# Narrow attention tiles: a bank of turned weights for each head, single score banks, scores in their own slot

## The chip, the cores and the metric

The kernel runs on the eight cores of one Trainium2 chip. Each core computes one batch of four whole (two cores share a batch, and the host takes half of the rows from each), and there is no traffic between the cores. The metric is the device time of the slowest core in microseconds, as the median of several runs.

## The reference

Two layers on x of shape 4 x 1024 x 128, in float32. What matters here is the first layer's attention with 8 heads of 64 columns, and that a small feed-forward part and the whole second layer stand beside it:

```
xn = layernorm(x);  t = xn * rsqrt(mean(xn*xn) + eps) * rms_w
gates = sigmoid(t @ w_gates)                 # one number per row and head
q, k, v = t @ wq, t @ wk, t @ wv             # 8 heads of 64
attn = softmax(causal(q @ k.T * 64**-0.5))   # 1024 x 1024 per head
x1 = x + sum_h((attn @ v) * gates) @ wo + ffn(xn)
ffn: r = sigmoid(xr @ W_r.T); out = r * (relu(xk @ W_k.T)**2 @ W_v.T)
y = layernorm(x1) -> projections, 4-tap convolutions, a gated delta rule
    in blocks of 32 rows, output product, and a binarised feed-forward
out = x1 + both parts of y
```

## The kernel before

Each engine has its own instruction list, written out by hand, and semaphores count what is done. Rows are worked in 8 tiles of 128; the heads go in pairs, so the attention is 32 pairs of work, p = 4 * tile + pair. Tile t attends to (t + 1) * 128 columns, so the work grows. Pairs 0 to 15 (tiles 0 to 3, up to 512 columns) are called narrow, pairs 16 to 31 wide (NARROW, `narrow(p)`).

The steps of a pair: `scores` (TensorE, L1472): for both heads q times K into PSUM, plus the causal mask (L1485, L1488). `maxima` (VectorE, L2087): the row maxima, negated, into nb (L2092). `exponentials` (ScalarE, L922): exp of each head's scores into Pbuf, with the row sums (L927). `turn_part` (TensorE, L1458): the weights are transposed 128 columns at a time into a PSUM bank (L1468). `copy_turned`: head 0's turned weights are copied to SBUF by VectorE (L1970, semaphore PTa_copied), head 1's by ScalarE (L918, PTb_copied). `weighted_values` (TensorE, L1492): V times the turned weights, into bank 5 (L1501).

TensorE walks through slots p = 0 to 33. In a slot stand, in this order: scores (see below); at a tile's start `turn_scales` of the tile before (L1519; it needs gsb, the gates over the row sums, L2075 of VectorE, made in `gate_scales` from all exponentials of the tile); turning head 1 of pair p-1; one slot after a tile's start `attention_out`, the product with wo (L1535), which needs OT (L2084); `extras(2p)`; the weighted values of pair p-1; turning head 0 of pair p; `extras(2p+1)`. The extras are pieces of other work, each at a fixed number k: the ffn's products (`hidden`, L994 and L999, k = 1 and 19), turning the second four tiles (`turn(1)`, L969 and L975, k = 5), values of these tiles (12, 14), their q and k (`project(1, pair)`, L1059, k = 25, 27, 29, 31), the binarised weights (L1070, k = 33, 35), and the front of layer two from k = 37 on (`f_xn` L1094 at 37, projections L1106 at 39 to 41, `f_gam` L1141 at 49, and so on).

VectorE's slot: gate_scales at a tile's start; maxima; `add_attention` one slot later; extras(2p); copy_turned of head 0; `scaled_rows` (OT) at a tile's start; extras(2p+1), where `place_k` (L1962) copies the projected k out of PSUM. ScalarE's slot: extras(2p-1); the scales' copy Rn (L935); copy_turned of pair p-1's head 1; both exponentials of pair p; extras(2p).

PSUM has 8 banks of 512 columns. In the narrow tiles a pair's heads have banks 0, 1 or 2, 3 by turns, so that pair p+1's scores can be made in slot p; both heads' turned weights go through bank 4, one after the other; bank 5 collects the weighted values; 6 and 7 serve the extras. In the wide tiles the scores of the two heads fill banks 0 to 3, and banks 4 and 7 hold turned weights, each for half of a head's blocks. Which slot makes whose scores is said by

```
def scores_in(p):
    return ([0] if p == 0 else []) + ([p] if not narrow(p) and p < NP else []) + ([p + 1] if narrow(p + 1) else [])
```

Of the kernel before, what the change touches and what calls it, by code (L numbers as in the profile page):

```python
# [22 lines left out]
def build(nc, A, out):  # L23
# [27 lines left out]
    with ExitStack() as ctx:  # L51
# [244 lines left out]
        def heads_banks(p, hh):  # L296
            return bank(2 * (p % 2) + hh) if narrow(p) else bank(2 * hh, 2)
# [20 lines left out]
        def turn_bank(part):  # L318
            return bank(7 if part else 4)
# [9 lines left out]

        def scores_in(p):  # L330
            return ([0] if p == 0 else []) + ([p] if not narrow(p) and p < NP else []) + ([p + 1] if narrow(p + 1) else [])
# [49 lines left out]
        def out_bank(tile):  # L381
            return bank(7 if tile < 3 else 6)
# [239 lines left out]
        def _(act):  # L622
# [290 lines left out]
            def copy_turned(p, part):  # L913
# [4 lines left out]
                act.activation(turned_weights(p, 1)[:, first * P:last * P], turn_bank(part)[:, 0:(last - first) * P],  # L918
# [36 lines left out]
        def _(pe):  # L955
# [8 lines left out]
            def turn(i):  # L964
# [9 lines left out]
                for t in range(4):  # L974
                    ins = pe.transpose(bank(7)[:, t * P:(t + 1) * P], tn[:, t, :], ident[:, :])  # L975
# [3 lines left out]
            def gates(i):  # L979
# [3 lines left out]
                for t in range(4):  # L983
                    ins = pe.matmul(bank(7 if i else 4)[:, t * H:(t + 1) * H], TT[:, (i * 4 + t) * P:(i * 4 + t + 1) * P],
                                    wg_sb[:, :], start=True, stop=True)
# [3 lines left out]
            def hidden(i):  # L989
# [8 lines left out]
                for t in range(4):  # L998
                    ins = pe.matmul(bank(7)[:, t * P:(t + 1) * P], xr[:, t * P:(t + 1) * P], w3T[:, 0, :],  # L999
# [4 lines left out]
            def values(i, t):  # L1004
# [6 lines left out]
                pe.matmul(bank(6 + t % 2 if i else 4 + t), TT[:, (i * 4 + t) * P:(i * 4 + t + 1) * P],  # L1011
# [31 lines left out]
            def project(half, pair):  # L1043
# [14 lines left out]
                for c, (weights, done) in enumerate(((wq_sb, "q_projected"), (wk_sb, "k_projected"))):  # L1058
                    pe.matmul(bank(at + c), weights[:, 2 * pair:2 * pair + 2, :].rearrange("p h e -> p (h e)"),  # L1059
# [398 lines left out]
            def turn_part(p, hh, part):  # L1458
                pe.wait_ge(S("exp_done"), 2 * p + hh + 1)
                if hh:  # L1460
                    pe.wait_ge(S("PTa_copied"), parts_before(p) + part + 1)
                elif part and narrow(p - 1):
                    pe.wait_ge(S("k_placed"), 2 * PAIRS)
                elif p:
                    pe.wait_ge(S("PTb_copied"), parts_before(p - 1) + part + 1)
                first, last = part_of(p, part)
                for j in range(first, last):
                    ins = pe.transpose(turn_bank(part)[:, (j - first) * P:(j - first + 1) * P], weights_of(p, hh)[:, j * P:(j + 1) * P], ident[:, :])  # L1468
# [770 lines left out]
```

## Time and profile before

| | us |
|---|---|
| median of 3 runs (367.2 to 367.54) | 367.48 |
| the profiled execution | 367.54 |
| its span on the slowest core, core 5 (first to last instruction) | 365.7 |
| spans of the eight cores | 358.5 to 365.7 |
| busy: TensorE, VectorE, ScalarE, GpSimd | 283.5, 234.9, 148.8, 83.3 |
| mean granted clock of TensorE, core 5 and core 3 | 0.874 and 0.890 |

The execution's time is 1.8 us more than its span: what lies ahead of the first and behind the last instruction. The chain that ended last is 55% TensorE, 31% VectorE, 7% ScalarE and 1% DMA. The granted clock is a share of 2.4 GHz: 0.50 is 1.2 GHz. "idle before" in a row is how long the engine stood still ahead of it and for whom. Slots begin on core 5 at 33.8 (slot 1), 42.9 (4), 100.1 (13), 116.7 (16), 133.1 (19) us.

### The profile page before, as it was taken

How to read it: one execution, taken by the hardware profiler on the slowest of the kernel's cores; microseconds unless marked ns; L12 is line 12 of the kernel's file. 1: busy time of each engine (PE TensorE's matmuls, PEld its weight loads, DVE VectorE, ACT ScalarE, POOL GpSimd, SP SyncE). 2: the span in 40 equal slices, each digit the busy share in tenths (PEclk: the TensorE clock that was granted, in tenths of full speed). 3: DMA queues.
4: the chain of work that ended last, by engine and by line, in shares of the span. 5: the costliest groups of instructions: out<-in, count | busy, mean ns of one | idle time of the engine just before them, and what ended most of it. 6: DMA issues, size and time to landing. Idle time of an engine off the chain costs nothing.

```text
span 365.7 us, 6780 instructions; the slowest of 8 cores (358.5 to 365.7 us)
## 1 busy us (share of the span) xinstructions
PE 283.5 (78%) x2647; PEld 205.3 (56%) x2647; DVE 234.9 (64%) x502; ACT 148.8 (41%) x332; POOL 83.3 (23%) x81
## 2 busy tenths in 40 slices
PE   0598789796898989878699998528768718996963
PEld 0345465463555765656487776515767516895952
DVE  2435734756454566886866669585999798544563
ACT  1224433434343665467534455409372620702011
POOL 1200300008410001815604005010747940000000
PEclk9999758789699999989989999876969975998695
DMA  5860000000000000000000000000000000000011
GB/s 128 174 66 1 2 1 0 2 0 2 0 0 2 3 1 2 0 2 0 2 0 4 3 2 2 0 2 0 0 1 2 4 0 0 3 2 2 2 31 30
DMA packets 9792, 4.34 MB, mean 12 GB/s; under 512 B 5024, under 2 KB 9504, under 8 KB 9760
## 3 DMA queue, kind: packets, MB, share of 16 engines
q1 hardware_dynamic: 9760, 3.89, 5.4%
q8 instruction: 22, 0.36, 0.4%
q14 instruction: 10, 0.08, 0.1%
HBM read 3.37 MB, written 0.52 MB: 11 GB/s over the span
## 4 chain that ended last, share of the span: by engine, by line
PE 55%; DVE 31%; ACT 7%; issue 5%; DMA 1%; SPq 0%; DVEq 0%; ACTq 0%
PE ps_all L1501 8%; PE ps_all L1468 8%; PE ps_all L1485 7%; PE ps_all L1217 6%; PE ps_all L1059 5%; DVE terms L1988 3%; DVE nb L2092 3%; DVE cy L1772 3%; PE ps_all L1299 2%; PE ps_all L1535 2%; DVE Tt L1992 2%; DVE gsb L2075 2%; PE ps_all L1134 2%; PE ps_all L1519 2%; PE ps_all L1174 2%
## 5 line engine op out<-in xcount | busy, mean ns | idle before, releaser
L2092 DVE TENSOR_REDUCE nb<-ps_all 128x1 f32<-128x128 f32 (+7 forms) x64 | 45.3, 750 | 21.3 <-PE ps_all L1488 21.2
L1501 PE MATMUL ps_all<-PT,V 128*64 128x128 f32 x576 | 43.8, 302 | 8.9 <-ACT PT L918 8.7
L1970 DVE COPY PT<-ps_all 128x384 f32<-128x384 f32 (+3 forms) x48 | 25.2, 553 | 38.6 <-PE ps_all L1468 38.5
L927 ACT ACTIVATE Pbuf<-ps_all,nb 128x128 f32<-128x128 f32 (+7 forms) x64 | 47.0, 745 | 4.6 <-DVE nb L2092 4.6
L1468 PE MATMUL ps_all<-ident,Pbuf 128*128 128x128 f32 x288 | 47.6, 295 | 1.2 <-ACT Pbuf L927 1.2
L1501 PEld LDWEIGHTS ps_all<-PT,V 128*64 128x64 f32 x576 | 35.7, 151 | 16.7 <-issue 15.7
L918 ACT ACTIVATE PT<-ps_all 128x384 f32<-128x384 f32 (+3 forms) x48 | 22.1, 489 | 53.5 <-PE ps_all L1468 53.3
L1485 PE MATMUL ps_all<-K,Qp 64*128 64x512 f32 (+3 forms) x192 | 41.6, 539 | 0.1
L1468 PEld LDWEIGHTS ps_all<-ident,Pbuf 128*128 128x128 f32 x288 | 33.4, 149 | 8.3 <-issue 5.1
L1485 PEld LDWEIGHTS ps_all<-K,Qp 64*128 64x128 f32 x192 | 16.6, 195 | 16.8 <-issue 15.5
L1299 PE MATMUL ps_all<-St,Qp 128*128 128x32 f32 x64 | 14.1, 307 | 12.6 <-ACT Qp L817 10.0
L1299 PEld LDWEIGHTS ps_all<-St,Qp 128*128 128x128 f32 x64 | 12.3, 236 | 16.4 <-ACT Qp L817 10.3
L1907 DVE TENSOR_TENSOR St<-ps_all,Bc 128x32 f32<-128x32 f32 x32 | 6.1, 190 | 16.8 <-PE ps_all L1299 16.4
L1988 DVE TENSOR_TENSOR terms<-Tt,Lt 128x2 f32<-128x2 f32 (+14 forms) x30 | 15.9, 530 | 0.7
L1772 DVE SCALAR_TENSOR_TENSOR cy<-qkv_in,conv_w,cy 128x512 f32<-128x512 f32 x12 | 13.7, 1184 | 4.1 <-ACT qkv_in L739 4.1
L1519 PE MATMUL ps_all<-ident,gsb 128*128 128x128 f32 x32 | 6.4, 334 | 12.3 <-DVE gsb L2075 12.2
L935 ACT ACTIVATE Rn<-ps_all 128x512 f32<-128x512 f32 x8 | 4.8, 599 | 26.2 <-PE ps_all L1519 26.2
L479 POOL TENSOR_TENSOR ce<-cy 128x512 f32<-128x512 f32 x2 | 2.1, 1040 | 57.1 <-ACT cy L649 57.1
L1217 PE MATMUL ps_all<-Rv,Tx 128*128 128x128 f32 (+1 forms) x64 | 9.4, 311 | 5.8 <-DVE Tx L1863 5.8
L927 ACT ACTIVATION_READ_ACCUMULATOR Pbuf<-ps_all,nb 128x1 f32 x64 | 13.5, 212 | 0.0
L1535 PE MATMUL ps_all<-wo_sb,xT_OT 128*128 128x128 f32 x64 | 10.1, 308 | 4.3 <-ACT gam L714 2.8
L1962 DVE COPY K<-ps_all 128x512 f32<-128x512 f32 x8 | 5.5, 692 | 12.2 <-PE ps_all L1059 12.2
(252 smaller groups left out, 551.9 us busy)
## 6 DMA issues: line engine op xcount, KB each, us to landing
X<-in_L_attn_tokens_dram SPq DMA_DIRECT2D x2, 256.0 KB, 3.8
hT<-in_L_ffn_w_dram SPq DMA_DIRECT2D x2, 256.0 KB, 5.6
kqT<-in_L_attn_wv_dram SPq DMA_DIRECT2D x1, 256.0 KB, 4.5
wq_sb<-in_L_attn_wq_dram SPq DMA_DIRECT2D x1, 256.0 KB, 5.2
wk_sb<-in_L_attn_wk_dram SPq DMA_DIRECT2D x1, 256.0 KB, 6.4
wo_sb<-in_L_attn_wo_dram SPq DMA_DIRECT2D x1, 256.0 KB, 6.1
Tt<-unit_dram SPq DMA_DIRECT2D x1, 256.0 KB, 9.0
out_dram<-res SPq DMA_DIRECT2D x1, 256.0 KB, 4.2
```

Source lines behind the costliest of these rows:

```text
L918: act.activation(turned_weights(p, 1)[:, first * P:last * P], turn_bank(part)[:, 0:(last - first) * P], ACT.Copy).then_inc(S("PTb_copied"), 1)
L927: act.activation(weights_of(p, hh)[:, 0:W], heads_banks(p, hh)[:, 0:W], ACT.Exp, bias=nb[:, u:u + 1], accum_out=rs[:, u:u + 1]).then_inc(S ...
L1059: pe.matmul(bank(at + c), weights[:, 2 * pair:2 * pair + 2, :].rearrange("p h e -> p (h e)"), TT[:, half * HALF:(half + 1) * HALF], start= ...
L1217: return pe.matmul(bank(at)[:, c:c + m], lhs[:, i, :], flat[:, i * n:i * n + m], start=True, stop=True)
L1299: pe.matmul(state_bank(s), Ax[:, n % NB, n // NB, :], St[:, state_before(s, n), :], start=True, stop=True).then_inc(S(f"AS{n}_done"), 1)
L1468: ins = pe.transpose(turn_bank(part)[:, (j - first) * P:(j - first + 1) * P], weights_of(p, hh)[:, j * P:(j + 1) * P], ident[:, :])
L1485: pe.matmul(heads_banks(p, hh)[:, c * 512:c * 512 + w], Qp[r, tile, pair, :], K[r, pair, c * 512:c * 512 + w], start=True, stop=c < tile // 4)
L1501: ins = pe.matmul(bank(5)[64 * hh:64 * hh + 64, pair * P:(pair + 1) * P], V[:, j, (2 * pair + hh) * E:(2 * pair + hh + 1) * E], turned_wei ...
L1772: v.scalar_tensor_tensor(row, qkv_in[:, i, k:k + CH * P], conv_w[:, i, k:k + 1], row, ALU.mult, ALU.add).then_inc(S(f"conv{i}_{k}"), 1)
L1970: v.tensor_copy(turned_weights(p, 0)[:, first * P:last * P], turn_bank(part)[:, 0:(last - first) * P]).then_inc(S("PTa_copied"), 1)
L1988: v.tensor_tensor(part, Tt[:, 0:i, :, 0:i].rearrange("p c b j -> p b c j"), Lt[:, 0:i, :, i].rearrange("p j b -> p b j").unsqueeze(2).to_b ...
L2092: v.tensor_reduce(nb[:, u:u + 1], heads_banks(p, hh)[:, 0:W], AX.X, ALU.max, negate=True).then_inc(S("max_ready"), 1)
```

## The change

Six things change, all in tables and orders; no arithmetic does.

- Narrow scores: head 0 in bank 0, head 1 in bank 2, for every pair (`heads_banks`). `scores_in` is gone: the scores and maxima of pair p stand in slot p, and wait for the exponentials of pair p-1.
- Narrow turned weights: head 0 in bank 4, head 1 in bank 7 (`turn_bank`). Turning waits for the copy of the same head of the pair before.
- What the extras had in bank 7, or in bank 7 beside bank 6, goes to bank 3.
- Scores(16), the first wide ones, wait until the q and k of all four pairs are placed (8 of each), where before they waited for pair 0's and each of the next three pairs for its own.
- On TensorE, in every slot, narrow and wide, extras(2p+1) comes ahead of turning head 0 of pair p.
- VectorE makes `maxima(p)` in slot p.

```
         def heads_banks(p, hh):
-            return bank(2 * (p % 2) + hh) if narrow(p) else bank(2 * hh, 2)
+            return bank(2 * hh) if narrow(p) else bank(2 * hh, 2)
...
-        def turn_bank(part):
-            return bank(7 if part else 4)
+        def turn_bank(p, hh, part):
+            return bank(7 if part or narrow(p) and hh else 4)
...
-        def scores_in(p):
-            return ([0] if p == 0 else []) + ([p] if not narrow(p) and p < NP else []) + ([p + 1] if narrow(p + 1) else [])
...
         def out_bank(tile):
-            return bank(7 if tile < 3 else 6)
+            return bank(3 if tile < 3 else 6)
...
-                    pe.matmul(bank(at + c), weights[:, 2 * pair:2 * pair + 2, :].rearrange("p h e -> p (h e)"),
+                    pe.matmul(bank((6, 3)[c] if half else at + c), weights[:, 2 * pair:2 * pair + 2, :].rearrange("p h e -> p (h e)"),
...
             def turn_part(p, hh, part):
                 pe.wait_ge(S("exp_done"), 2 * p + hh + 1)
-                if hh:
+                if narrow(p):
+                    pe.wait_ge(S("PTb_copied" if hh else "PTa_copied"), p)
+                elif hh:
                     pe.wait_ge(S("PTa_copied"), parts_before(p) + part + 1)
-                elif part and narrow(p - 1):
-                    pe.wait_ge(S("k_placed"), 2 * PAIRS)
-                elif p:
+                elif narrow(p - 1):
+                    pe.wait_ge(S("PTb_copied" if part else "PTa_copied"), p)
+                else:
                     pe.wait_ge(S("PTb_copied"), parts_before(p - 1) + part + 1)
...
             def scores(p):
                 tile, pair = p // PAIRS, p % PAIRS
-                if not narrow(p):
+                if p:
                     pe.wait_ge(S("exp_done"), 2 * p)
-                elif p >= 2:
-                    pe.wait_ge(S("exp_done"), 2 * (p - 1))
-                if tile == NARROW // PAIRS:
-                    pe.wait_ge(S("q_placed"), PAIRS + pair + 1)
-                    pe.wait_ge(S("k_placed"), PAIRS + pair + 1)
+                if p == NARROW:
+                    pe.wait_ge(S("q_placed"), 2 * PAIRS)
+                    pe.wait_ge(S("k_placed"), 2 * PAIRS)
...
             for p in range(SLOTS):
-                for those in scores_in(p):
-                    scores(those)
+                if p < NP:
+                    scores(p)
...
                 if 1 <= p <= NP:
                     weighted_values(p - 1)
+                extras(2 * p + 1)
                 if p < NP:
                     for part in range(parts(p)):
                         turn_part(p, 0, part)
-                extras(2 * p + 1)
...
-                for those in scores_in(p):
-                    maxima(those)
+                if p < NP:
+                    maxima(p)
```

How the instructions move, at three places of TensorE's list. The lines of the changed kernel are 1 to 4 lower than before. First the front, slots 0 and 1: the scores (into ps_all, out of K and Qp) with their masks, the turning (out of ident and Pbuf), and the ffn's products (cy, qk_n). Before:

```order
L1485 MATMUL ps_all<-K,Qp 128x128
L1488 MATMUL ps_all<-causal,identb 128x128 x2
L1485 MATMUL ps_all<-K,Qp 128x128 x2
L1488 MATMUL ps_all<-causal,identb 128x128 x2
L1468 MATMUL ps_all<-ident,Pbuf 128x128 [waits exp_done]
L994 MATMUL ps_all<-cy,qk_n 128x512 [waits V_even,xrk_ready]
L999 MATMUL ps_all<-qk_n,cy 128x128 [waits V_odd]
L999 MATMUL ps_all<-qk_n,cy 128x128 x3
L1485 MATMUL ps_all<-K,Qp 128x128 [waits exp_done]
```

And now:

```order
L1482 MATMUL ps_all<-K,Qp 128x128
L1485 MATMUL ps_all<-causal,identb 128x128 x2
L991 MATMUL ps_all<-cy,qk_n 128x512 [waits V_even,xrk_ready]
L996 MATMUL ps_all<-qk_n,cy 128x128 [waits V_odd]
L996 MATMUL ps_all<-qk_n,cy 128x128 x3
L1467 MATMUL ps_all<-ident,Pbuf 128x128 [waits PTa_copied,exp_done]
L1482 MATMUL ps_all<-K,Qp 128x128 [waits exp_done]
```

The second pair's scores have moved behind, and the ffn's products stand ahead of the first turning.

Second, the end of slot 15 and the start of slot 16: turning head 0 of pair 15, the last projection (TT with wq_sb and wk_sb), the first wide scores, the scales (gsb). Before:

```order
L1468 MATMUL ps_all<-ident,Pbuf 128x128 [waits PTb_copied,exp_done]
L1468 MATMUL ps_all<-ident,Pbuf 128x128 x3
L1059 MATMUL ps_all<-TT,wq_sb 128x512 [waits k_placed,q_placed]
L1059 MATMUL ps_all<-TT,wk_sb 128x512
L1485 MATMUL ps_all<-K,Qp 128x512 [waits k_placed,q_placed,exp_done]
L1485 MATMUL ps_all<-K,Qp 128x512
L1485 MATMUL ps_all<-K,Qp 128x128 x2
L1488 MATMUL ps_all<-causal,identb 128x128 x2
L1519 MATMUL ps_all<-ident,gsb 128x128 [waits q_placed,gs_ready]
```

And now:

```order
L1056 MATMUL ps_all<-TT,wq_sb 128x512 [waits k_placed,q_placed]
L1056 MATMUL ps_all<-TT,wk_sb 128x512
L1467 MATMUL ps_all<-ident,Pbuf 128x128 [waits PTa_copied,exp_done]
L1467 MATMUL ps_all<-ident,Pbuf 128x128 x3
L1482 MATMUL ps_all<-K,Qp 128x512 [waits k_placed,q_placed,exp_done]
L1482 MATMUL ps_all<-K,Qp 128x512
L1482 MATMUL ps_all<-K,Qp 128x128 x2
L1485 MATMUL ps_all<-causal,identb 128x128 x2
L1516 MATMUL ps_all<-ident,gsb 128x128 [waits q_placed,gs_ready]
```

Projection and turning have changed places. On VectorE the order is as before: copy of the turned weights, then place_k.

Third, the end of slot 24, in the wide tiles, where the odd step is the product of laG. Before:

```order
L1468 MATMUL ps_all<-ident,Pbuf 128x128 [waits PTb_copied,exp_done]
L1468 MATMUL ps_all<-ident,Pbuf 128x128 x3
L1468 MATMUL ps_all<-ident,Pbuf 128x128 [waits PTb_copied,exp_done]
L1468 MATMUL ps_all<-ident,Pbuf 128x128 x2
L1141 MATMUL ps_all<-laG,masks 128x512 [waits tok_copied,log_decays_ready]
```

And now:

```order
L1138 MATMUL ps_all<-laG,masks 128x512 [waits tok_copied,log_decays_ready]
L1467 MATMUL ps_all<-ident,Pbuf 128x128 [waits PTb_copied,exp_done]
L1467 MATMUL ps_all<-ident,Pbuf 128x128 x3
L1467 MATMUL ps_all<-ident,Pbuf 128x128 [waits PTb_copied,exp_done]
L1467 MATMUL ps_all<-ident,Pbuf 128x128 x2
```

The same exchange stands in slots 16 to 29 wherever an odd step of TensorE's is there.

## Rows read from the trace of the kernel before

**Rows 1.** The page's first line: spans of the cores
```profile
span 365.7 us, 6780 instructions; the slowest of 8 cores (358.5 to 365.7 us)
```

**Rows 2.** Waits, 34 to 121 us: us in total, times, longest
```profile
PE ps_all L1519 <- DVE gsb L2075: 7.4, 3, 4.4
...
PE ps_all L1501 <- ACT PT L918: 6.0, 9, 0.8
```

**Rows 3.** Timeline, slot 2: start us, us, engine, line, tiles, [idle before]
```profile
35.74 0.49 PE L1485 MATMUL ps_all<-K,Qp 64*128 64x128 f32 x4
...
36.44 0.49 DVE L2092 TENSOR_REDUCE nb<-ps_all 128x1 f32<-128x128 f32 x2 [0.29 <-PE ps_all L1488]
...
36.80 0.36 ACT L927 ACTIVATE Pbuf<-ps_all,nb 128x128 f32<-128x128 f32 x1
```

**Rows 4.** Timeline, the front, slots 0 and 1
```profile
30.23 0.75 DVE L1646 SCALAR_TENSOR_TENSOR cy<-xT_OT,mu,ce 128x512 f32<-128x512 f32 x1
...
31.81 0.33 PE L1468 MATMUL ps_all<-ident,Pbuf 128*128 128x128 f32 x1 [0.95 <-ACT Pbuf L927]
...
31.98 1.03 PE L994 MATMUL ps_all<-cy,qk_n 128*128 128x512 f32 x2
...
33.83 0.49 PE L1485 MATMUL ps_all<-K,Qp 64*128 64x128 f32 x4
```

**Rows 5.** Timeline, slot 4: TensorE turns the scales of tile 0
```profile
45.09 1.12 PE L1519 MATMUL ps_all<-ident,gsb 128*128 128x128 f32 x4 [1.30 <-DVE gsb L2075]
```

**Rows 6.** Timeline, slot 7: VectorE's maxima of the next pair
```profile
64.50 1.01 DVE L2092 TENSOR_REDUCE nb<-ps_all 128x1 f32<-128x384 f32 x2
```

**Rows 7.** Timeline, slot 13: scores and the product with wo
```profile
100.07 1.13 PE L1485 MATMUL ps_all<-K,Qp 64*128 64x512 f32 x4
...
101.70 1.06 PE L1535 MATMUL ps_all<-wo_sb,xT_OT 128*128 128x128 f32 x8
```

**Rows 8.** Timeline, end of slot 15 and start of slot 16
```profile
114.36 0.66 PE L1468 MATMUL ps_all<-ident,Pbuf 128*128 128x128 f32 x4
...
114.85 1.02 PE L1059 MATMUL ps_all<-TT,wq_sb 128*128 128x512 f32 x2
115.12 0.69 DVE L1970 COPY PT<-ps_all 128x512 f32<-128x512 f32 x1 [2.33 <-PE ps_all L1468]
...
116.67 1.35 PE L1485 MATMUL ps_all<-K,Qp 64*128 64x512 f32 x8
116.77 0.69 DVE L1962 COPY K<-ps_all 128x512 f32<-128x512 f32 x1 [0.96 <-PE ps_all L1059]
...
118.36 0.66 PE L1519 MATMUL ps_all<-ident,gsb 128*128 128x128 f32 x4
```

**Rows 9.** Timeline, end of slot 18: turning pair 18, turning xn
```profile
131.64 0.76 PE L1468 MATMUL ps_all<-ident,Pbuf 128*128 128x128 f32 x5
...
132.54 0.66 PE L1094 MATMUL ps_all<-ident,xn 128*128 128x128 f32 x4
```

**Rows 10.** Timeline, slots 24 and 25: laG, product with wo
```profile
174.14 1.02 PE L1141 MATMUL ps_all<-laG,masks 128*128 128x512 f32 x2
...
180.64 1.49 PE L1535 MATMUL ps_all<-wo_sb,xT_OT 128*128 128x128 f32 x8 [2.79 <-ACT gam L714]
```

**Rows 11.** Timeline, slot 20: the scales of tile 4
```profile
138.69 0.69 DVE L2075 TENSOR_TENSOR gsb<-rinv,G 128x512 f32<-128x512 f32 x1
...
140.18 0.61 PE L1519 MATMUL ps_all<-ident,gsb 128*128 128x128 f32 x4
```

**Rows 12.** Windows, 46 to 50 us: busy by engine, granted clock, DMA
```profile
46.00:50.00 4.00, 3.43 (x17) 3.06 (x16) 0.00 (x0) 1.68 (x6) 0.00 (x0) 0.50 0.01 2
```

**Rows 13.** Timeline of core 3, the same two places
```profile
36.51 0.66 PE L975 MATMUL ps_all<-ident,tok 128*128 128x128 f32 x4 [0.26 <-DVE tok L1629]
...
111.84 0.66 PE L1519 MATMUL ps_all<-ident,gsb 128*128 128x128 f32 x4
```

**Rows 14.** Timeline of core 5, turning the second four tiles
```profile
39.09 1.12 PE L975 MATMUL ps_all<-ident,tok 128*128 128x128 f32 x4
```

More of the change, by code:

```diff
@@ L917, in copy_turned @@
                 first, last = part_of(p, part)
-                act.activation(turned_weights(p, 1)[:, first * P:last * P], turn_bank(part)[:, 0:(last - first) * P],
+                act.activation(turned_weights(p, 1)[:, first * P:last * P], turn_bank(p, 1, part)[:, 0:(last - first) * P],
                                ACT.Copy).then_inc(S("PTb_copied"), 1)
@@ L974, in turn @@
                 for t in range(4):
-                    ins = pe.transpose(bank(7)[:, t * P:(t + 1) * P], tn[:, t, :], ident[:, :])
+                    ins = pe.transpose(bank(3 if i else 7)[:, t * P:(t + 1) * P], tn[:, t, :], ident[:, :])
                 ins.then_inc(S("tn_turned"), 1)
@@ L983, in gates @@
                 for t in range(4):
-                    ins = pe.matmul(bank(7 if i else 4)[:, t * H:(t + 1) * H], TT[:, (i * 4 + t) * P:(i * 4 + t + 1) * P],
+                    ins = pe.matmul(bank(3 if i else 4)[:, t * H:(t + 1) * H], TT[:, (i * 4 + t) * P:(i * 4 + t + 1) * P],
                                     wg_sb[:, :], start=True, stop=True)
@@ L998, in hidden @@
                 for t in range(4):
-                    ins = pe.matmul(bank(7)[:, t * P:(t + 1) * P], xr[:, t * P:(t + 1) * P], w3T[:, 0, :],
+                    ins = pe.matmul(bank(3)[:, t * P:(t + 1) * P], xr[:, t * P:(t + 1) * P], w3T[:, 0, :],
                                     start=True, stop=True)
@@ L1010, in values @@
                     pe.wait_ge(S("V_odd" if t % 2 else "V_even"), 2 * i + 1)
-                pe.matmul(bank(6 + t % 2 if i else 4 + t), TT[:, (i * 4 + t) * P:(i * 4 + t + 1) * P],
+                pe.matmul(bank((3 if t % 2 else 6) if i else 4 + t), TT[:, (i * 4 + t) * P:(i * 4 + t + 1) * P],
                           wv_sb[:, :, :].rearrange("p h e -> p (h e)"), start=True, stop=True).then_inc(S("v_done"), 1)
@@ L1467, in turn_part @@
                 for j in range(first, last):
-                    ins = pe.transpose(turn_bank(part)[:, (j - first) * P:(j - first + 1) * P], weights_of(p, hh)[:, j * P:(j + 1) * P], ident[:, :])
+                    ins = pe.transpose(turn_bank(p, hh, part)[:, (j - first) * P:(j - first + 1) * P], weights_of(p, hh)[:, j * P:(j + 1) * P], ident[:, :])
                 ins.then_inc(S("PT_turned"), 1)
@@ L1959, in place_k @@
                 nth = half * PAIRS + pair
-                at = 2 * (nth % 2) if half == 0 else 6
                 v.wait_ge(S("k_projected"), nth + 1)
-                v.tensor_copy(K[:, pair, half * HALF:(half + 1) * HALF], bank(at + 1)).then_inc(S("k_placed"), 1)
+                v.tensor_copy(K[:, pair, half * HALF:(half + 1) * HALF], bank(3 if half else 2 * (nth % 2) + 1)).then_inc(S("k_placed"), 1)
             def copy_turned(p, part):
@@ L1969, in copy_turned @@
                 first, last = part_of(p, part)
-                v.tensor_copy(turned_weights(p, 0)[:, first * P:last * P], turn_bank(part)[:, 0:(last - first) * P]).then_inc(S("PTa_copied"), 1)
+                v.tensor_copy(turned_weights(p, 0)[:, first * P:last * P], turn_bank(p, 0, part)[:, 0:(last - first) * P]).then_inc(S("PTa_copied"), 1)
             def solve_start(s, p):
```

8 lines of the change are left out of this document (4 added, 4 removed).

## The prediction, made before the changed kernel ran

> **What bounds the kernel now.** The time of the whole is 367.5 us and the span of the slowest core 365.7 us, with the cores between 358.5 and 365.7 [rows 1]. I read the chain of waits first: it lies on TensorE for most of the attention and crosses to VectorE at a few places, never to a DMA. Then the waits of the narrow tiles (34 to 121 us): TensorE stands still there 7.4 us for gsb, the scales that VectorE makes once a tile, and 6.0 us, at most 0.8 at a time, between turning head 1's weights and multiplying them with V, while ScalarE copies them [rows 2]. No row names VectorE's copy of the turned weights (PTa) or the bank of turned weights as what TensorE waits for. So the two waits that the own banks take away are worth nothing that I can find, and the sum is made of what moves. I count in slots: slot p holds the second half of pair p-1 and the first half of pair p; slot 16 is the first wide one.
>
> **A steady narrow slot.** In the slot that starts at 35.74 TensorE makes the next pair's scores, VectorE takes the maxima 0.70 us later, and ScalarE starts the slot's own first exponential 1.06 us after the start, since its copy of turned weights stands before it [rows 3]. After the change that exponential needs maxima of the same slot. The first one ends a quarter us after 36.44 (half of the 0.49 for two), that is 0.95 us into the slot, and the exponential starts at 1.06: hidden. With 512 columns the maximum is longer, but so are the four transposes and the copy. What costs nothing here is covered by the chain transpose, copy on ScalarE; the cover is gone where VectorE is late with the maxima, or where another engine waits for what VectorE does behind a moved step.
>
> **The front, -1.1 us.** Before, both first pairs' scores are made and then TensorE stands 0.95 us until it can turn head 0 at 31.81; the ffn's products (L994, L999) follow and slot 1 starts at 33.83 [rows 4]. Now only pair 0's scores come first, and the ffn's products, which need the mixed input that VectorE ends at 30.98, run while the exponential is made. From about 31.04 the products take 1.85 us (33.83 - 31.98), the transpose 0.16: slot 1 starts at 33.05 instead of 33.83, 0.8 early. Slot 2 then puts the eight turns of the second four tiles ahead of turning pair 2's head 0; they wait for VectorE's xn, which keeps its place behind the maxima, so that by my estimate 0.2 is given back. In slot 3 a 128-column pair stands where a 256-column one stood, and slot 4 starts about 0.95 early. The wait for gsb that ends at 45.09 (1.30 us) [rows 5] is over when VectorE has done its list, about 1.1 early. I take -1.1; bounds 0 (all given back to the waits) and -1.6.
>
> **Slots 4 to 12, 0 us.** Each slot has one pair's scores as before, one pair later. In slot 7 VectorE is full: the two maxima start at 64.50 and take 1.01 us [rows 6]. They are now pair 7's own and the exponentials wait for them, ending some 0.2 us after the point at which TensorE wants to go on, and against that they are a third narrower. Slot 11 makes 384 columns in place of 512. Both signs, a few tenths: taken as 0, bounds -0.4 and +0.3.
>
> **The scores that were ahead, +1.2 us.** Slot 15 had none; now pair 15's are made there. The row at 100.07 prices them [rows 7]: 1.13 us for four matmuls of 512 columns, whose ends overlap what follows, and two short masks behind them, 1.2 in all. Bounds 1.0 and 1.4.
>
> **Slot 13, +0.4 us.** The first projection now comes before turning head 0. VectorE's three steps, each 0.6 to 0.7 (copy, OT, place k), then all lie behind slot 13's start, and TensorE's product with wo, which needs the last of them, started 1.63 us after the slot (101.70 - 100.07) [rows 7]. It can now start at 0.1 + 0.61 + 0.61 + 0.69 + 0.05 = 2.06 us. Bounds 0 and 0.6.
>
> **Slot 16, +1.4 us.** The last projection now stands ahead of turning head 0 of pair 15, and scores(16) waits for all placed q and k. Before, VectorE copied at 115.12 behind the transposes of 114.36 and placed k at 116.77, while scores(16), which needed one pair only, started at 116.67; TensorE turned the scales at 118.36 [rows 8]. Now the four transposes end the slot at T, like the projection did. VectorE copies from T + 0.25 on (115.12 - 114.85, the next matmul's start being their end), places k from T + 0.86 to T + 1.55, and the scores start at T + 1.6 in place of T + 0.05. They take 1.5 (1.35 and two masks, whose ends overlap), so the scales are turned at T + 3.1; before it was T + 1.7. The rise of 1.4 is on the path, with nothing of TensorE's to fill it. Bounds 0.8 and 1.8.
>
> **Slots 18 and 24, +0.9 us each.** In the wide tiles the odd step comes ahead of turning too. In slot 18 TensorE turned pair 18 (131.64, 0.76) while VectorE ended xn, then turned xn at 132.54, and then made the next scores [rows 9]. Now it waits for xn first, and the 0.65 us of transposes come behind; VectorE's copies and moments are also some 0.25 later, since slot 17's weights are turned before. In slot 24 the product of laG (1.02 us for two, 0.9 apart) starts at 174.14, behind the transposes. VectorE's copy of those, OT, the squares, ScalarE's gam and TensorE's product at 180.64, for which it stood 2.79 us, are one chain [rows 10]: the copy starts 0.9 later, and so does everything behind. Bounds 0.4 and 1.2 each.
>
> **Slots 20 and 28, +0.2 us each.** The scales end at 139.38 (138.69 + 0.69), and TensorE turns them at 140.18 [rows 11]; with the matmul of slot 19's odd step (L1106) ahead of the transposes VectorE's list ends 0.9 later, at 140.3. Slot 28 has the same shape. Bounds 0 and 0.4. In the other slots the moved step finds its input ready, and VectorE has a gap longer than the shift.
>
> The sum: -1.1 + 0 + 1.2 + 0.4 + 1.4 + 0.9 + 0.9 + 0.2 + 0.2 = +4.1. Two small gains stand against it: ScalarE gets the projections 0.7 earlier, and GpSimd then starts its convolution earlier and shares less time with VectorE's; I take -0.3 (an estimate: half of the 0.66 of the transposes it goes ahead of [rows 9]; bounds 0 and -0.6). Together +3.8, against the profiled execution's own 367.54, which is within 0.1 of the median: **371.3 us**.
>
> **The rivals.**
> *The clock falls once more.* TensorE's granted clock was 0.50 from 46 to 50 us, behind the waits of slot 4 [rows 12]. If the new stand-still of 1.6 us in slot 16 does the same, two or three us of work run at 1.2 instead of 2.4 GHz and half their time is added: 371.3 + 1.5 = 372.8, and with a second such place 374. The Trainium skill, TensorE: Matmul & The Clock Gate, "A second HAM failure mode: psum-queue depth-cycling", says that short idle gaps between groups of matmuls that cycle through PSUM banks bring the clock down again and again; by that rule single score banks would also cost in every narrow slot, and the 1.5 would be the least. The trace agrees so far as that clock of 0.50 goes. Against it: 1.6 us is short beside the waits of the front, which came in a row.
> *The clock is kind (not slower).* Core 3 turned the second four tiles at 36.51 and core 5 at 39.09, 2.6 us apart; at the scales of slot 16 they were 111.84 and 118.36, 6.5 apart [rows 8, 13, 14]. The 3.9 between are stretches of low clock that only the slow cores have. The front moves by a us against them. If the slowest cores lose these stretches, the time is 371.3 - 3.9 = 367.4. It decides only where every slow core escapes, since the slowest sets the time.
> *The order costs nothing.* If the moved steps are covered after all (slots 13 to 28 at 0) and the own banks' freedom eats the rest, front and added scores cancel: 367.6. Against it: the chain of waits runs through just these steps of VectorE.
> *The change doesn't free the banks.* Turning still waits for the copy of the pair before; this is so, but it changes no term.
>
> **The numbers.** The sum 0.63 (its own range 369.8 to 372.8), the clock falling 0.14 (372.8 to 374.5), the kind clock 0.13, no cost 0.10. Of the last two, which both lie near the time before, 0.11 falls below by over 0.2% (0.7 us, about what can be told from no change), 0.08 within, 0.04 above. Faster 0.11, same 0.08, slower 0.81. The range, 367.2 to 374.2, leaves out about a tenth on either side.
>
> **What would show it.** After the change: no wait of 0.95 us in the front; slot 4's scales about 1.1 us early; a wait of TensorE of about 1.6 us for K placed ahead of the first wide scores; the product with wo in slot 13 waiting for VectorE; xn turned ahead of pair 18's weights; the wait for gam in slot 25 near 3.7 instead of 2.8. It is wrong if the first wide scores start without such a wait, if waits for maxima (TensorE on ScalarE's Pbuf) appear in most narrow slots, or if the slowest core has more or fewer stretches at the low clock than before.

## The result, and the profile after

The changed kernel took **372.51 us** (median of 4 runs, 372.26 to 372.97), the kernel before 367.51 beside it on the same chip. The ratio is 1.0129, with a 95% interval of 1.0098 to 1.016: slower by 5.0 us, where the forecast was 371.3, + 3.8. The profiled execution took 372.97 us. An execution in which the cores of one die took over 1% longer than those of the other, at a lower granted clock, is left out of the times below. The page's first line of after, which answers to [rows 1]:

```profile
span 371.1 us, 6778 instructions; the slowest of 8 cores (366.3 to 371.1 us)
```

The slowest core is now core 4, and every row of after here is of core 4 unless another is named. The groups of instructions, of the page of after (line, engine, operation, tiles, count | busy us, mean ns | idle time ahead of them and what ended most of it):

```profile
L1467 PE MATMUL ps_all<-ident,Pbuf 128*128 128x128 f32 x288 | 46.4, 291 | 1.3 <-ACT Pbuf L924 1.3
...
L1482 PE MATMUL ps_all<-K,Qp 64*128 64x512 f32 (+3 forms) x192 | 41.9, 542 | 1.7 <-DVE K L1958 1.5
```

L1467 turns the weights and L1482 makes the scores. In the whole kernel TensorE waits 1.3 us for exponentials ahead of turning, so scores that are made in their own slot do not stop it pair by pair; and the scores have one large wait, 1.5 us for a K that VectorE places (L1958). The same in the list of waits from 34 to 121 us, which answers to [rows 2] (us in total, times, longest):

```profile
PE ps_all L1516 <- DVE gsb L2071: 6.0, 3, 4.4
PE ps_all L1498 <- ACT PT L915: 5.2, 8, 0.8
PE ps_all L1482 <- DVE K L1958: 1.5, 1, 1.5
...
PE ps_all L1532 <- DVE K L1958: 0.3, 1, 0.3
PE ps_all L1467 <- ACT Pbuf L924: 0.2, 1, 0.2
```

The two waits that stood there before are a little shorter, and the two for K are new. Now the places, in order of time, from the timeline of TensorE (start us, us, line, tiles, count, [idle before <- releaser]). Slots 0, 1 and 4, which answer to [rows 4, 5]:

```profile
30.39 1.13 PE L991 MATMUL ps_all<-cy,qk_n 128*128 128x512 f32 x2 [0.81 <-DVE cy L1643]
...
32.25 0.27 PE L1467 MATMUL ps_all<-ident,Pbuf 128*128 128x128 f32 x1
32.45 0.49 PE L1482 MATMUL ps_all<-K,Qp 64*128 64x128 f32 x4
...
43.67 1.11 PE L1516 MATMUL ps_all<-ident,gsb 128*128 128x128 f32 x4 [0.26 <-DVE gsb L2071]
```

The wait of 0.95 for the first exponential is gone and the ffn's products stand in its place. They start behind a wait of their own, 0.81 for the mixed input (cy), which the prediction had priced: slot 1 starts 0.7 early, measured from the front's projections. And the wait for gsb in slot 4 is 0.26 instead of 1.30. Slots 13, 15 and 16, which answer to [rows 7, 8]:

```profile
100.69 1.16 PE L1532 MATMUL ps_all<-wo_sb,xT_OT 128*128 128x128 f32 x8 [0.33 <-DVE K L1958]
...
111.16 1.13 PE L1482 MATMUL ps_all<-K,Qp 64*128 64x512 f32 x4
111.33 0.69 DVE L1966 COPY PT<-ps_all 128x512 f32<-128x512 f32 x1 [3.52 <-PE ps_all L1467]
...
112.34 0.61 PE L1467 MATMUL ps_all<-ident,Pbuf 128*128 128x128 f32 x4
...
114.81 1.13 PE L1056 MATMUL ps_all<-TT,wq_sb 128*128 128x512 f32 x2
115.77 1.02 PE L1056 MATMUL ps_all<-TT,wk_sb 128*128 128x512 f32 x2
116.63 0.60 PE L1467 MATMUL ps_all<-ident,Pbuf 128*128 128x128 f32 x4
118.77 1.35 PE L1482 MATMUL ps_all<-K,Qp 64*128 64x512 f32 x8 [1.54 <-DVE K L1958]
120.05 0.28 PE L1485 MATMUL ps_all<-causal,identb 128*128 128x128 bf16 x2
120.18 0.61 PE L1516 MATMUL ps_all<-ident,gsb 128*128 128x128 f32 x4
```

The scores at 111.16 are the ones that were made a slot ahead before. They stand between turning head 0 and turning head 1 (112.34), and VectorE's copy of head 0 is over at 112.02, before head 1 is due. The four transposes end the slot at about 117.2, and then TensorE stands for 1.54 us. VectorE in that stretch:

```profile
117.34 0.69 DVE L1966 COPY PT<-ps_all 128x512 f32<-128x512 f32 x1 [3.52 <-PE ps_all L1467]
117.95 0.68 DVE L1958 COPY K<-ps_all 128x512 f32<-128x512 f32 x1
```

It copies the turned weights first, because its list says so, and K lies behind that copy though it was ready earlier. Slots 18, 24 and 25, which answer to [rows 9, 10]:

```profile
134.32 0.66 PE L1091 MATMUL ps_all<-ident,xn 128*128 128x128 f32 x4 [0.81 <-DVE xn L1741]
134.81 0.71 PE L1467 MATMUL ps_all<-ident,Pbuf 128*128 128x128 f32 x5
...
175.25 1.12 PE L1138 MATMUL ps_all<-laG,masks 128*128 128x512 f32 x2
176.21 0.93 PE L1467 MATMUL ps_all<-ident,Pbuf 128*128 128x128 f32 x7
...
183.77 1.65 PE L1532 MATMUL ps_all<-wo_sb,xT_OT 128*128 128x128 f32 x6 [3.94 <-ACT gam L711]
```

Last the windows of core 4 and then of core 3, the last row of each from the product with wo in slot 25 to the scales of tile 6 (busy by engine PE, PEld, DVE, ACT, POOL, then the granted clock, the DMA share and GB/s). The first row is the stretch with the wait of 1.54, the next two the stretch with the wait of 3.94 and what follows it:

```profile
117.00:123.00 6.00, 3.62 (x37) 2.59 (x34) 3.65 (x6) 2.18 (x5) 0.00 (x0) 1.00 0.00 0
...
180.00:185.00 5.00, 1.23 (x6) 1.23 (x6) 4.63 (x5) 2.23 (x6) 1.90 (x2) 0.83 0.00 0
185.00:190.00 5.00, 5.00 (x37) 4.45 (x37) 2.35 (x7) 1.56 (x4) 1.29 (x2) 0.50 0.00 0
183.77:206.85 23.08, 22.84 (x214) 17.50 (x214) 13.99 (x26) 9.63 (x20) 6.79 (x7) 0.86 0.01 1
```

```profile
185.00:190.00 5.00, 5.00 (x50) 4.50 (x49) 2.43 (x8) 1.52 (x5) 1.04 (x1) 0.83 0.00 0
183.52:205.11 21.59, 21.35 (x214) 16.17 (x214) 13.98 (x26) 9.62 (x20) 6.79 (x7) 0.93 0.01 2
```

Both cores are busy all five microseconds from 185 on. Core 4 ran 37 products there at a clock of 0.50 (1.2 GHz), core 3 ran 50 at 0.83, which is both levels mixed. Over the whole stretch both made the same 214 products, core 4 in 23.08 us at a mean clock of 0.86 and core 3 in 21.59 at 0.93.

**Where the 5.4 us of the two profiled executions went.** I lay core 4 of after on core 5 of before at the front's projections (26.12 and 26.76 us) and read how much later each mark is:

| up to | later than before, us | step | forecast |
|---|---|---|---|
| scales of tile 0, slot 4 | -0.78 | front -0.78 | -1.1 |
| scales of tile 2, slot 12 | -0.93 | slots 4 to 12 -0.15 | 0 |
| product with wo, slot 13 | -0.37 | +0.56 | +0.4 |
| scales of tile 3, slot 16 | +2.46 | slots 15 and 16 +2.83 | +1.2 and +1.4 |
| product with wo, slot 21 | +3.22 | slots 18 and 20 +0.76 | +0.9 and +0.2 |
| scales of tile 5, slot 24 | +2.57 | -0.65 | -0.3 |
| product with wo, slot 25 | +3.77 | +1.20 | +0.9 |
| scales of tile 6, slot 28 | +5.42 | +1.65 | +0.2 |
| product with wo, slot 33 | +6.20 | +0.78 | 0 |

Less the 0.64 by which core 4 starts ahead, 5.56 is left, and 5.4 is the difference of the spans. The first seven steps come to 3.77, and their forecast with the -0.3 was 3.6. Part of this agreement is luck: single steps missed by -0.35 to +0.32 and cancel. The last two come to 2.4 where 0.2 was forecast, and core 3 has almost nothing of them. Core 3 still ends at 370.3 us, only 0.8 before core 4, since behind slot 33 it takes 129.9 us and core 4 takes 128.1; why is not taken apart here.

### The profile page after: what moved, and what is told of

Read it like the earlier page. It is cut to its first block, busy times and chain, and to the rows that moved or that the text cites. A ratio compares the mean times of both kernels' runs of the same rounds, so it can differ in the third digit from the quotient of the medians.

```text
span 371.1 us, 6778 instructions; the slowest of 8 cores (366.3 to 371.1 us)
## 1 busy us (share of the span) xinstructions
PE 285.1 (77%) x2647; PEld 206.6 (56%) x2647; DVE 234.1 (63%) x502; ACT 148.8 (40%) x332; POOL 82.8 (22%) x81
## 4 chain that ended last, share of the span: by engine, by line
PE 55%; DVE 30%; ACT 7%; issue 5%; DMA 1%; SPq 0%; DVEq 0%; ACTq 0%
PE ps_all L1498 9%; PE ps_all L1467 7%; PE ps_all L1482 6%; PE ps_all L1214 5%; PE ps_all L1056 5%; DVE terms L1984 3%; PE ps_all L1532 3%; DVE cy L1769 3%; PE ps_all L1296 2%; DVE nb L2088 2%; DVE Tt L1988 2%; DVE gsb L2071 2%; PE ps_all L1516 2%; PE ps_all L1131 2%; DVE PT L1966 2%
## 5 line engine op out<-in xcount | busy, mean ns | idle before, releaser
L1467 PE MATMUL ps_all<-ident,Pbuf 128*128 128x128 f32 x288 | 46.4, 291 | 1.3 <-ACT Pbuf L924 1.3
L1482 PE MATMUL ps_all<-K,Qp 64*128 64x512 f32 (+3 forms) x192 | 41.9, 542 | 1.7 <-DVE K L1958 1.5
L1467 PEld LDWEIGHTS ps_all<-ident,Pbuf 128*128 128x128 f32 x288 | 34.5, 149 | 8.6 <-issue 5.4
L1482 PEld LDWEIGHTS ps_all<-K,Qp 64*128 64x128 f32 x192 | 16.9, 198 | 15.2 <-issue 14.5
L1532 PE MATMUL ps_all<-wo_sb,xT_OT 128*128 128x128 f32 x64 | 11.0, 326 | 5.8 <-ACT gam L711 3.9
L1532 PEld LDWEIGHTS ps_all<-wo_sb,xT_OT 128*128 128x128 f32 x64 | 9.8, 234 | 6.9 <-ACT gam L711 4.2
```

The source lines that it names most:

```text
L1467: ins = pe.transpose(turn_bank(p, hh, part)[:, (j - first) * P:(j - first + 1) * P], weights_of(p, hh)[:, j * P:(j + 1) * P], ident[:, :])
L1482: pe.matmul(heads_banks(p, hh)[:, c * 512:c * 512 + w], Qp[r, tile, pair, :], K[r, pair, c * 512:c * 512 + w], start=True, stop=c < tile // 4)
L1532: ins = pe.matmul(out_bank(tile)[:, 0:P], OT[:, pair * P:(pair + 1) * P], wo_sb[:, pair, :], start=(pair == 0), stop=(pair == PAIRS - 1))
```

## The experiments

Each kernel ran beside the kernel before on the same chip (367.4 to 367.9 there in every set). For the differences from the changed kernel I take its 372.5, which comes from another set; its own interval is 1.1 us to either side, so a difference of a microsecond between two medians is weak by itself, and the times between marks in the traces decide. The list that decides nearly all of them is the order in a slot of TensorE, where the changed kernel has the odd step ahead of turning head 0:

```
extras(2 * p + 1)
if p < NP:
    for part in range(parts(p)):
        turn_part(p, 0, part)
```

**wide_back**: the odd step behind the turning again from slot 16 on.

```
-                extras(2 * p + 1)
+                ahead = p < NARROW
+                if ahead:
+                    extras(2 * p + 1)
...
+                if not ahead:
+                    extras(2 * p + 1)
```

> The changed kernel with the odd step back behind turning head 0 in the wide slots (16 and on), the narrow part as changed. My theory (the order of TensorE's list costs the time, where VectorE or a later step waits behind it): the terms of slots 18, 20, 24 and 28 go, 2.2 us, and with them the longer wait for gam and the low clock behind it, up to 1.5 more: 368.8 to 370.3, against 372.5 for the change. Rival (single score banks and maxima in their own slot cost it, in the narrow tiles; the wide order is harmless): 372.5.

Measured: 370.92 us (370.72 to 371.09), ratio 1.0087 [1.0071, 1.0102]; 1.6 below the changed kernel, where 2.2 to 3.7 was expected: a miss. In its trace the waits for xn and for the longer gam are gone, and against core 4 of after, slots 18 to 20 give back 0.73 and slot 24 gives back 1.2, as the terms say. But from the product with wo in slot 21 to the scales of tile 5 it takes 2.0 us longer, for two reasons. 0.65 is the gain that the new order had brought there (below, the term of GpSimd); the expectation left it out. The other 1.35 is low clock: four of its cores, the slowest among them, take 23.5 us for this stretch and the other four 22.1 (core 4, 160 to 169: clock 0.62, where core 4 of after has 1.00). The kernel before shows the same 23.5 on its core 6.

**slot24_back**: the same with `ahead = p != 24`.

> The changed kernel with the odd step back behind turning head 0 in slot 24 alone. My theory: the wait for gam returns from 3.9 to about 2.8 us, worth 0.9 to 1.2, and if the stretch of low clock behind it also shortens, 1 to 1.5 more: 370.0 to 371.6. If the low clock there has another cause: 371.4. Rival (narrow tiles): 372.5.

Measured: 371.35 us (371.06 to 371.94), ratio 1.0095 [1.0079, 1.0111]: 1.2 below the changed kernel. The wait for gam is 2.78 again. The term of slot 24 is on the path at its full size.

**slot18_back**: `ahead = p != 18`.

> The changed kernel, with slot 18's odd step (turning xn) behind the turning of pair 18's weights as before. My theory (the term of 0.9 us, of which the trace shows a wait of 0.81 for xn): 371.4 to 371.8, with no wait of TensorE for xn over 0.3. The rival, that the wait for xn is made good by slot 20's scales: no change, 372.5.

Measured: 371.48 us (370.7 to 372.04), ratio 1.011 [1.0089, 1.0131]: 1.0 below, within what the theory gave. There is no wait for xn. By the marks it is worth 0.54: from the scales of tile 3 to those of tile 4 it takes 21.95 us on the cores, in the changed kernel 22.49. The rest of the 1.0 is not accounted for.

**before_ahead**: the kernel before (its banks, its scores one pair ahead), with the odd step ahead in all slots.

> The kernel before with only the order changed: the odd step ahead of turning head 0 in every slot; score banks and turned banks as before, scores one pair ahead. My theory: front -0.8, slot 13 +0.4, slot 16 +0.75 (gsb later, no wait for all placed k), slots 18 to 28 +2.2, low clock 0 to +1.5: 370 to 371.6. Rival (banks and own slot cost it): 367.5 or, with the front's gain, 366.7.

Measured: 373.63 us (372.41 to 373.92, three executions), ratio 1.0152 [1.013, 1.0175]: a miss, slower than the changed kernel itself. The trace of its core 2 shows a wait that no other kernel has:

```profile
112.78 0.63 PE L1468 MATMUL ps_all<-ident,Pbuf 128*128 128x128 f32 x4 [0.94 <-DVE PT L1974]
```

In slot 15 head 0's and head 1's weights are turned one behind the other with no scores between, since those were made a slot ahead, and both heads use one bank: head 1 waits 0.94 us for VectorE's copy of head 0. Own banks would free it, and so do scores in their own slot: in the changed kernel they stand between the two turnings, and head 1's starts 0.32 us after the copy's end (112.34, 111.33 + 0.69). On all its cores and in every narrow slot head 1 is turned at least 0.08 us after that end, and the turning that did wait here starts 0.15 after it. Head 0 is turned at least 0.5 us after ScalarE's copy for the pair before. So with its scores where they are, the changed kernel's second bank takes away no wait of even 0.1 us. Much of the other surplus is clock: 122 to 126 us ran at 0.57, and TensorE's marks move by 1.57 there.

**before_slot0**: the kernel before, with the odd step (the ffn's products) ahead in slot 0 alone.

> The kernel before with the odd step (the ffn's products) ahead of turning head 0 in slot 0 alone. My theory: the 0.95 us wait of TensorE at 31.8 us is filled with the products, slot 1 starts 0.8 early, and the scales of tile 0 too: 366.7, 366.3 to 367.1 unless the clock's stretches move. If the front's gain is lost at the next wait: 367.5.

Measured: 367.34 us (366.78 to 368.12, 12 runs) against 367.87, ratio 0.9989 [0.9977, 1.0]. The products now start where TensorE stood:

```profile
30.54 1.12 PE L994 MATMUL ps_all<-cy,qk_n 128*128 128x512 f32 x2 [0.17 <-DVE cy L1650]
```

From slot 4 on every mark of its core 4 is 0.7 to 0.8 earlier than on core 2 of before, up to 330 us. Behind that the two cores' stretches of low clock differ, and the spans end at 365.2 and 365.3. Half a microsecond of it shows in the median, with an interval that just reaches no change. It is the one run that came out below the kernel before.

**narrow_back**: the changed kernel, odd step ahead only for `p >= NARROW`.

> The changed kernel, with the odd step behind the turning again in the narrow slots (0 to 15) and ahead of it in the wide ones. My theory: the front's gain goes (scales of slot 4 some 0.8 us later than after the change), the product with wo in slot 13 no longer waits for VectorE (-0.4), and the first wide scores no longer wait 1.5 us for K (their wait under 0.3), since VectorE places K behind a projection made early: in sum +0.8 - 0.4 - 0.9 (the 1.4 less the time of TensorE's turning that stands ahead again) = -0.5, so 371.4 to 372.4. The rival, that the order in the narrow slots costs nothing or gains all along: 373.0 or more.

Measured: 371.08 us (369.22 to 371.6), ratio 1.0094 [1.0069, 1.0119], 0.3 below what was expected. On its slowest core, core 6, TensorE waits 1.59 us for the first exponential, the product with wo in slot 13 doesn't wait, and the wait of slot 16's first scores for K is 0.88, not under 0.3: a part of that wait is not the order's. The next ones separate the two.

**only0**: the changed kernel, odd step ahead in slot 0 alone.

> The changed kernel (own banks, own slot for the scores), with the odd step ahead of the turning in slot 0 alone. My theory: what is left is the front's gain (-0.8) and the scores that were ahead (+1.2, slot 15), so the kernel before + 0.4: 367.7 to 368.6. The rival, that the own banks and single score banks cost by themselves (waits of TensorE for maxima, a clock that falls between groups of matmuls): 370 or more.

Measured: 369.71 us (368.97 to 370.69, four of eight executions; 370.33 over all eight), ratio 1.0067 [1.0041, 1.0092]: 1.1 us over the theory's upper end. In the profiled one two cores have spans of 367.6 and 367.4, the other six 360.3 to 362.4. On core 2, against core 2 of before, the marks show slot 15's scores at +1.29 (forecast 1.2) and one more step:

```profile
117.08 1.35 PE L1482 MATMUL ps_all<-K,Qp 64*128 64x512 f32 x8 [0.88 <-DVE K L1962]
...
118.48 0.61 PE L1516 MATMUL ps_all<-ident,gsb 128*128 128x128 f32 x4
```

So the first wide scores wait for K with the old order too, and that costs 0.66. Its marks move by another 2.0 us in the stretch of low clock from 180 on, below.

**before_waitk**: the kernel before, with this wait alone.

```
                 if tile == NARROW // PAIRS:
-                    pe.wait_ge(S("q_placed"), PAIRS + pair + 1)
-                    pe.wait_ge(S("k_placed"), PAIRS + pair + 1)
+                    pe.wait_ge(S("q_placed"), 2 * PAIRS)
+                    pe.wait_ge(S("k_placed"), 2 * PAIRS)
```

> The kernel before, where the first wide scores wait for all placed q and k, as after the change, and nothing else is changed. My theory, that this wait alone is worth what only0 showed: a wait of TensorE of 0.88 us for K ahead of the scores, the scales 0.66 later, so the kernel before + 0.5 to + 0.8. The rival, that it has a cost only together with the moved scores of pair 15: the kernel before, within 0.2.

Measured: 368.00 us against 367.64, ratio 1.0019 [0.9998, 1.0041]. The rows are those of only0:

```profile
117.59 1.35 PE L1485 MATMUL ps_all<-K,Qp 64*128 64x512 f32 x8 [0.88 <-DVE K L1962]
...
119.00 0.61 PE L1519 MATMUL ps_all<-ident,gsb 128*128 128x128 f32 x4
```

The scales are turned 0.66 later than before at this step. The median's + 0.4 and the ratio's + 0.7 fit it; the interval doesn't quite exclude nothing, the marks in the trace do.

**place_first**: the changed kernel, VectorE's list in slot 15 with the placing of K ahead of its copy of the turned weights.

```
+                if p == NARROW - 1:
+                    extras(2 * p + 1)
...
-                extras(2 * p + 1)
+                if p != NARROW - 1:
+                    extras(2 * p + 1)
```

> The changed kernel, with VectorE placing the last K in slot 15 ahead of its copy of the turned weights instead of behind it. My theory, that slot 16's wait for K placed is on the path: the first wide scores wait about 0.9 us instead of 1.54, and the time falls by 0.3 to 0.7 us, to 371.8 to 372.2. The rival, that the later copy of the turned weights takes the place of that wait (product with V or turning late): no change, 372.5.

Measured: 370.87 us (370.59 to 371.37), ratio 1.0098 [1.0077, 1.0119]: 1.6 below the changed kernel, more than was expected.

```profile
118.81 1.35 PE L1482 MATMUL ps_all<-K,Qp 64*128 64x512 f32 x8 [0.44 <-DVE K L1958]
...
120.21 0.60 PE L1516 MATMUL ps_all<-ident,gsb 128*128 128x128 f32 x4
```

The wait fell from 1.54 to 0.44 and the scales come 1.1 earlier by the marks. The wait is on the path, one for one. The remaining half microsecond I put down to the clock, as the stretch behind 183 us is long on none of its cores; that is argued, not shown.

**split_wait**: why is there a wait for all K at all? The own bank for head 1 is bank 7, so the second half's K product moved to bank 3, and bank 3 holds the last 128 columns of head 1's wide scores. Only these have to wait:

```
                 if p == NARROW:
-                    pe.wait_ge(S("q_placed"), 2 * PAIRS)
-                    pe.wait_ge(S("k_placed"), 2 * PAIRS)
+                    pe.wait_ge(S("q_placed"), PAIRS + 1)
+                    pe.wait_ge(S("k_placed"), PAIRS + 1)
...
                     for hh in range(2):
+                        if p == NARROW and c and hh:
+                            pe.wait_ge(S("q_placed"), 2 * PAIRS)
+                            pe.wait_ge(S("k_placed"), 2 * PAIRS)
```

> The changed kernel, where the first wide scores wait for pair 0's K alone, and only their last 128 columns, which go to the bank that the last K product lies in, wait until VectorE has placed it. My theory: the wait of 1.54 us moves behind four matmuls of 1.3 us in all, and the scales, which VectorE ends at 119.46, are turned at about 119.5 instead of 120.18: -0.6 us, 371.5 to 372.1. The rival, that what is behind (the maxima and VectorE's list) sets slot 17's start: no change, 372.5.

Measured: 371.57 us (370.46 to 371.91), ratio 1.0108 [1.0084, 1.0132]: 0.9 below the changed kernel. TensorE of core 6 (scores are L1485 in this kernel):

```profile
115.05 1.12 PE L1056 MATMUL ps_all<-TT,wq_sb 128*128 128x512 f32 x2
...
117.40 1.34 PE L1485 MATMUL ps_all<-K,Qp 64*128 64x512 f32 x6
...
119.01 0.69 DVE L2074 TENSOR_TENSOR gsb<-rinv,G 128x512 f32<-128x512 f32 x1
119.01 0.46 PE L1485 MATMUL ps_all<-K,Qp 64*128 64x128 f32 x2 [0.27 <-DVE K L1961]
...
119.75 0.66 PE L1519 MATMUL ps_all<-ident,gsb 128*128 128x128 f32 x4
```

From the projection to the scales it takes 4.70 us (119.75 - 115.05), in the changed kernel 5.37 (120.18 - 114.81): 0.67 of the 1.54 come back, since after that VectorE's gsb is the later one (119.01 + 0.69).

**only0_split**: both together, own banks and own slot with the old order (but for slot 0) and the split wait.

> only0 (own banks, own slot, odd step ahead in slot 0 alone) with the first wide scores waiting for all placed K only ahead of their last 128 columns. My theory: the wait of 0.88 goes, the scales of slot 16 come 0.6 earlier than in only0, and the run is at only0 - 0.6, 369.4 to 370.0; what is left over the kernel before is slot 15's scores less the front's gain, and stretches of low clock. The rival, that they cost nothing there: 370.3.

Measured: 367.94 us against 367.64 (10 executions), ratio 1.0002 [0.9981, 1.0022]: the time of the kernel before, and 1.8 below only0 where 0.6 was expected: a miss. The split wait gives back 0.66 by the marks (17.94 us from the product with wo in slot 13 to the scales of tile 3, in only0 18.60). For the rest, both have two cores with a long stretch behind 180 us, but in only0_split these two are cores that had gained elsewhere. From the scales of tile 2 to those of tile 3 it takes 27.26 us, before 25.97: the 1.29 more are slot 15's scores alone. So with the wait split the banks and the slot of the scores cost these 1.3, and slot 0's gain of 0.8 stands against them. What the changed kernel has beyond that is the unsplit wait (0.66), the odd step ahead of turning from slot 1 on, and stretches of low clock.

**before_24ahead**: the kernel before with slot 24's odd step alone ahead, made to see whether the longer wait for gam brings the low clock behind it.

> The kernel before, with the odd step (the product of laG) ahead of turning in slot 24 alone. My theory: the wait for gam goes from 2.79 to 3.9 us and the kernel before + 1.1 to + 1.4. The rival, that the longer wait also brings a long stretch of low clock at 180 to 190 us: + 2.5 or more.

Measured: 370.74 us (369.94 to 371.2), ratio 1.0081 [1.0062, 1.0099]: + 3.1, where the wait alone gives + 1.2. This one went to the rival, though not on every core. On cores 1, 4 and 7 the marks move by + 1.2 at slot 25 and by next to nothing behind it; on the other five there is a long stretch. Core 5:

```profile
181.84 2.07 PE L1535 MATMUL ps_all<-wo_sb,xT_OT 128*128 128x128 f32 x8 [3.94 <-ACT gam L714]
```

```profile
185.00:190.00 5.00, 5.00 (x41) 4.55 (x39) 2.56 (x5) 0.07 (x1) 0.00 (x0) 0.68 0.00 0
```

and core 1 in the same window, at full clock:

```profile
185.00:190.00 5.00, 5.00 (x44) 3.69 (x39) 2.31 (x5) 0.21 (x1) 0.00 (x0) 1.00 0.00 0
```

**The stretch behind slot 25, over all kernels.** The time from the product with wo in slot 25 to the scales of tile 6 in slot 28 holds the same work in all kernels and hardly a wait. It shows three lengths, and the granted clock goes with them: 19.8 us at a mean of 1.00, 21.2 to 21.7 at 0.92 or 0.93, 22.3 to 23.1 at 0.86 to 0.88. Where it is long, the product with wo in slot 33 is in 12 of 15 cores 0.7 to 0.9 late as well. Each core of one profiled execution gives one value (from the timelines; eight cores a kernel):

| kernel | wait for gam | us to the scales of tile 6 | cores with 22.2 or more |
|---|---|---|---|
| before, before_slot0, before_waitk | 2.8 | 21.2 to 21.4 | 0 of 24 |
| wide_back, slot24_back | 2.8 | 21.2 to 21.7 | 0 of 16 |
| only0, only0_split | 2.8 | 19.8, 21.2 or 22.6 | 4 of 16 |
| before_24ahead | 3.9 | 21.3 or 22.3 to 22.8 | 5 of 8 |
| changed kernel | 3.9 | 21.5 or 22.8 to 23.1 | 4 of 8 |
| narrow_back, place_first, split_wait | 3.9 | 21.5 to 21.7 | 0 of 24 |
| slot18_back, before_ahead | 3.9 | 21.5 to 21.7, 22.6, 23.1 | 2 of 16 |

Of the 56 cores with the long wait 11 have the long stretch, of the 56 with the short wait 4. The long wait goes with it more often, but it is neither enough for it nor needed. The cores of one execution are not independent trials, so these counts are weak. The long stretch was in the changed kernel's slowest core, and there it is 1.4 and 0.8 of the 5.4; the other 0.3 of slot 28's step is the order (21.7 us against 21.4 before, at the same clock).

## Why the prediction came out right, and where it did not

The direction, and that TensorE would wait for VectorE at just these places, came out as said; the time was 1.2 above the sum, inside the range.

- **Steady slots at nothing.** Held: TensorE waits 0.2 us for Pbuf between 34 and 121 us, and slots 4 to 12 moved by -0.15. Only0_split has single score banks and scores in their own slot all through, and with slot 0's gain in it takes the time of before.
- **The front, -1.1.** -0.8 on core 4, -0.9 by slot 12. Before_slot0 shows that 0.8 of it is the ffn's products in the idle time, by itself.
- **The scores that were ahead, +1.2.** +1.29 in only0.
- **Slot 13, +0.4.** +0.56, with the wait of 0.33 for K. Gone in narrow_back.
- **Slot 16, +1.4.** Slots 15 and 16 together measured 2.83 against 2.6. The wait of 1.6 for K came as 1.54. The prediction named both reasons, the moved projection and the wait for all placed K, and did not divide the price: 0.66 comes from the wait, which before_waitk shows with nothing moved, and the order adds the rest. It did not ask either what the wait was for; it is the price of the own bank.
- **Slots 18 and 24, +0.9 each.** Slot 24 measured +1.2 and was worth 1.2 by itself; slot 18's and 20's terms were 0.76 together against 1.1, of which slot 18 is 0.54 by the marks of slot18_back.
- **GpSimd earlier, -0.3.** -0.65 between slots 21 and 24, just past the bound of -0.6. The mechanism held. In slot 21 GpSimd starts its second multiplication (sq) 3.24 us after the slot's start in place of 3.90, and VectorE's two convolution steps beside it take 2.49 us in place of 3.13. All cores of the kernels with the new order in slots 19 to 23 have 2.5 there, before_ahead with the old banks among them; all cores of the others have 3.1, wide_back among them. The rows before (slot 21 starts at 145.45) and after (148.03):

```profile
149.35 1.04 POOL L516 TENSOR_TENSOR sq<-qkv_in,conv_w 128x512 f32<-128x512 f32 x1
149.47 3.13 DVE L1772 SCALAR_TENSOR_TENSOR cy<-qkv_in,conv_w,cy 128x512 f32<-128x512 f32 x2
```

```profile
151.27 1.04 POOL L513 TENSOR_TENSOR sq<-qkv_in,conv_w 128x512 f32<-128x512 f32 x1
...
152.06 2.49 DVE L1769 SCALAR_TENSOR_TENSOR cy<-qkv_in,conv_w,cy 128x512 f32<-128x512 f32 x2
```

- **The own banks at nothing.** Right that they free nothing, by the rows at 111.33 and 112.34; the wait of 0.94 in before_ahead needs the scores a slot ahead as well. But they are not free: they bring the wait for all placed K, 0.66.
- **The clock.** This is the step that failed. The likeliest case had none of it, and the rival put it behind the new wait in slot 16, where the granted clock stayed 1.00 from 117 to 123 us. It came behind slot 25 instead, at + 2.2 us on the slowest core, somewhat over the 1.5 of the rival, and more of the low clock on the slowest core (0.867 against 0.874) was one of the prediction's own signs of being wrong. The rival's rule would have cost in the narrow slots too. Only0_split's 1.0002 shows no such cost, and the mean granted clock of the eight cores from slot 1 to slot 16 is 0.84 before, 0.84 in only0_split with single score banks, and 0.82 in before_ahead with the old ones. The Trainium skill, TensorE: Matmul & The Clock Gate, "A second HAM failure mode: psum-queue depth-cycling", tells of a kernel where short idle gaps between groups of matmuls that cycle through PSUM banks bring the clock down again and again; for single score banks no run here shows that. What makes a core's stretch long or short stays open: neither the wait in front of it nor the bank layout decides it alone.

## What to carry to other kernels

A bank given to one tenant is taken from another: ask first whether any row waits for the bank (here none did), then look for the wait that the displaced one brings (here one line, 0.66 us), and put it ahead of the one product that needs it. Moving work ahead on one engine pays only where that engine stood idle, as in slot 0; elsewhere ask which engine's list is fed by what it is moved past, and whether a chain ends there. And with stretches of low clock of some 2 us that come and go by the core, single terms are read from marks in the trace, since a median of the slowest core holds both.

## What the hardware showed that was not expected

- Stretches of low clock stand at the same places of the program in kernel after kernel, but not on every core. In only0 six cores are at full clock from 67 to 74 and from 180 to 187 us and end at 360.3 to 362.4; two are at low clock there (0.52 and 0.52 from 67 to 74, 0.52 and 0.54 from 180 to 187) and end at 367.4 and 367.6.
- The same work behind slot 25 took 19.8, 21.2 to 21.7 or 22.3 to 23.1 us, and nothing between.
- Between the product with wo in slot 21 and the scales of tile 5 the same holds: four cores of wide_back and one of the kernel before took 23.5 us, the others of both 22.1.
